# Twelve tables selected two at a time with ids spread by TensorE, and layer 1 between the units of the next gram

## The edit

Twelve tables are selected and 14 gathered. The first two are selected one by one, the rest in five pairs: one VectorE operation makes the one-hots of two tables. The ids of a step are spread over the partitions by a product on TensorE, out of which ScalarE copies them, in the place of a DMA. Gathered rows have a ring of two tiles. Turned groups pass through three banks behind the selection, gram units through three. Layer 1 of a tile stands in pieces between the gram units of the next tile, and layer 2 behind it. The weights of layer 1 lie where the one-hots were. Copies out of a bank keep the order of the samples, and the move of the picked pairs writes with a stride.

```diff
-SELECTED = 8
+SELECTED = 12
...
-    OB = 8
+    HT = 4
+    RB = 2
+    GB = 3
...
+    steps = [(0,)] + [(1,)] * (1 - S % 2) + [(i, i + 1) for i in range(2 - S % 2, S, 2)]
+    NSTEP = len(steps)
...
+    groups = [(t, q) for t in (0, 1) for q in range(NG)]
+    AFTER = [0] + [min(n + 1 + max(0, n - NSTEP + 2), 2 * NG - 1) for n in range(NSTEP - 1)] + [2 * NG - 1]
+    turns = groups + [moved(0)]
+    for t in range(1, T - 1):
+        turns += [(t + 1, 0), (t + 1, 1), moved(t), (t - 1, None)] + [(t + 1, q) for q in range(2, NG)]
+    turns += [(T - 2, None), moved(T - 1), (T - 1, 0, None), (T - 1, 1, None)]
...
+    bank_of = [4 + n % 2 if n < AFTER[-1] else 3 + (n - AFTER[-1]) % 3 for n in range(len(turns))]
...
+    def by_act(n):
+        return n < AFTER[-1] or (turns[n][-1] is not None and turns[n][1] % 2 == 0)
...
+        ids_i = sb("ids_i", [S, BP], i32)
+        ids_f = sb("ids_f", [S, BP], f32r)
...
-        rows = sb("rows", [P, T, M, P])
+        ident_r = sb("ident_r", [S, S], f32r)
+        rows = sb("rows", [P, RB, M, P])
         feats = sb("feats", [P, T, SB, Q, SLOT])
-        ids_bc = [sb(f"ids_bc{i}", [P, T * P], i32) for i in range(TB)]
-        tab_hi = [sb(f"tab_hi{i}", [P, CHUNKS, P], f32r) for i in range(2)]
-        tab_lo = [sb(f"tab_lo{i}", [P, CHUNKS, P], f32r) for i in range(2)]
-        onehots = sb("onehots", [RP, OB, T * P], f32r)
+        ids_bc = [sb(f"ids_bc{i}", [P, 2, BP]) for i in range(2)]
+        tab_hi = [sb(f"tab_hi{i}", [P, CHUNKS, P], f32r) for i in range(HT)]
+        tab_lo = [sb(f"tab_lo{i}", [P, CHUNKS, P], f32r) for i in range(HT)]
+        onehots = sb("onehots", [P, CHUNKS, 2, BP], f32r)
         stage = [sb(f"stage{i}", [P, CHUNKS * P]) for i in range(TB)]
-        distance = sb("distance", [P, T * P])
+        distance = sb("distance", [P, 2, BP])
...
+        spare = onehots[:].rearrange("p c e n -> p (c e n)")[:, 0:2 * (NK + 1) * H1]
+        w1_hi, w1_lo = (spare.rearrange("p (v k n) -> p v k n", v=2, n=H1)[:, v] for v in (0, 1))
...
+        banks = ctx.enter_context(nc.psum_tensor("banks", [P, 8, H1], f32))
+        l1_ps, l2_ps = banks[:, 6, :], banks[:, 7, :]
+        l2_last = banks[:, 2, :]
+        def bank(n, k):
+            return banks[:, 2 * (n % 2) + k, :]
+        def tr_ps(n):
+            return banks[:, bank_of[n], :].rearrange("p (c n) -> p c n", n=P)
+        def gram_ps(u):
+            return banks[:, u % GB, 0:HB * SLOT].rearrange("p (i g) -> p i g", g=SLOT)
...
-                    if i >= TB:
-                        sp.wait_ge(onehot_by_dve, (CHUNKS - 1) * (i - TB + 1))
-                        sp.wait_ge(onehot_by_act, i - TB + 1)
-                    sp.dma_start(ids_bc[i % TB][:], ids_rows[i, :].partition_broadcast(P)).then_inc(
-                        ids_bc_loaded[i % TB], 16)
...
+                    if t >= RB and m % Q == 0:
+                        pool.wait_ge(transposed, turns.index((t - RB, m // Q)) + 1)
                     nc.gpsimd.indirect_dma_start(
-                        out=rows[:, t, m, :], out_offset=None, in_=tables[m],
+                        out=rows[:, t % RB, m, :], out_offset=None, in_=tables[m],
                         in_offset=bass.IndirectOffsetOnAxis(ap=ids_sb[:, t, m:m + 1], axis=0),
                     ).then_inc(gathered[t][m // Q], 16)
...
+            def spread_ids(n):
+                if n == 0:
+                    pe.wait_ge(ids_float, 1)
+                    pe.wait_ge(ident_r_ready, 1)
+                else:
+                    pe.wait_ge(ids_copied, n)
+                for k, i in enumerate(steps[n]):
+                    last = nc.tensor.matmul(banks[:, 6 + k, :], ident_r[:, i:i + 1].to_broadcast([S, P]), ids_f[:],
+                                            start=True, stop=True)
+                last.then_inc(ids_spread, 1)
...
+            def select_pair(n):
+                pe.wait_ge(hi_ready, steps[n][1] + 1)
+                pe.wait_ge(lo_ready, steps[n][1] + 1)
+                if n >= 2:
+                    pe.wait_ge(selected_copied, n - 1)
+                for c in range(CHUNKS):
+                    if c < CHUNKS - 1:
+                        pe.wait_ge(onehot_by_dve, by_dve(n, c))
+                    else:
+                        pe.wait_ge(onehot_by_act, n + 1)
+                    for k, i in enumerate(steps[n]):
+                        for part in (0, 1):
+                            last = nc.tensor.matmul(bank(n, k), tab_part(i, part)[:, c, :], onehots[0:RP, c, k, :],
+                                                    start=(c == 0 and part == 0),
+                                                    stop=(c == CHUNKS - 1 and part == 1))
+                    last.then_inc(onehot_used, 1)
...
-                if u >= U:
-                    pe.wait_ge(picked_by_dve, u - U + 1)
+                    turned = [turns.index((t, q)) for q in range(NG)]
+                    pe.wait_ge(turn_by_act, max(act_turns(n + 1) for n in turned if by_act(n)))
+                    if t >= 1:
+                        pe.wait_ge(turn_by_dve, max(dve_turns(n + 1) for n in turned if not by_act(n)))
+                if u >= GB:
+                    pe.wait_ge(picked_by_dve, u - GB + 1)
...
-                        last = nc.tensor.matmul(tr_ps[n % 2][SLOT * j:SLOT * (j + 1), :, SB * s:SB * (s + 1)],
+                        last = nc.tensor.matmul(tr_ps(n)[SLOT * j:SLOT * (j + 1), :, s:P:Q],
...
-            warm_up()
-            for i in range(S):
-                select(i)
-                if 1 <= i <= NG:
-                    transpose_group(0, i - 1)
-            for q in range(S - 1, NG):
-                transpose_group(0, q)
-            transpose_group(1, 0)
-            transpose_group(1, 1)
+            warm_up(WARM // 2)
+            spread_ids(0)
+            spread_ids(1)
+            warm_up(WARM // 2)
+            for n in range(NSTEP):
+                if len(steps[n]) == 1:
+                    select_one(n)
+                else:
+                    select_pair(n)
+                if n + 2 < NSTEP:
+                    spread_ids(n + 2)
+                for t, q in turns_after(n):
+                    transpose_group(t, q)
             gram(0, 0)
             gram(0, 1)
-            transpose_group(1, 2)
+            transpose_group(1, NG - 1)
             gram(0, 2)
-            for q in range(3, NG):
-                transpose_group(1, q)
             gram(0, 3)
-            gram(1, 0)
+            layer1_dense(0)
             move_picked(0)
-            gram(1, 1)
-            layer1(0)
-            transpose_group(2, 0)
-            gram(1, 2)
-            transpose_hidden(0)
-            gram(1, 3)
-            transpose_group(2, 1)
-            layer2(0)
-            move_picked(1)
-            transpose_group(2, 2)
-            layer1(1, range(3, NG))
-            for t in range(2, T - 1):
+            for t in range(1, T):
                 gram(t, 0)
+                layer1_hi(t - 1, range(1, 3))
+                gram(t, 1)
+                layer1_hi(t - 1, range(3, NK + 1))
+                gram(t, 2)
+                layer1_lo(t - 1)
+                gram(t, 3)
+                if t == T - 1:
+                    break
+                transpose_group(t + 1, 0)
+                transpose_group(t + 1, 1)
+                move_picked(t)
                 transpose_hidden(t - 1)
-                gram(t, 1)
-                transpose_group(t + 1, 0)
-                gram(t, 2)
-                gram(t, 3)
-                transpose_group(t + 1, 1)
+                transpose_group(t + 1, 2)
+                layer1_dense(t)
+                for q in range(3, NG):
+                    transpose_group(t + 1, q)
                 layer2(t - 1)
-                move_picked(t)
-                transpose_group(t + 1, 2)
-                layer1(t, range(3, NG - 1) if t == T - 2 else range(3, NG))
-            transpose_group(T - 1, NG - 1)
             transpose_hidden(T - 2)
-            gram(T - 1, 0)
-            gram(T - 1, 1)
-            gram(T - 1, 2)
-            gram(T - 1, 3)
+            move_picked(T - 1)
+            last_layer1_dense()
+            last_layer1_hi(0)
+            last_layer1_lo(0)
+            last_layer1_hi(1)
+            last_transpose_hidden(0)
+            last_layer1_lo(1)
             layer2(T - 2)
-            move_picked(T - 1)
-            last_layer1(0)
-            last_layer1(1)
-            layer2_start(T - 1)
-            layer2_hi(T - 1, range(0, CH))
+            layer2_start(T - 1, l2_last[:, 0:H2])
...
+            def copy_ids(n):
+                act.wait_ge(ids_spread, n + 1)
+                if n >= 2:
+                    act.wait_ge(onehot_by_dve, by_dve(n - 2, CHUNKS - 2))
+                    act.wait_ge(onehot_by_act, n - 1)
+                nc.scalar.activation(ids_of(n), banks[:, 6:6 + len(steps[n]), :], ACT.Copy).then_inc(ids_copied, 1)
...
```

(188 more changed lines are left out.)

238 lines of the change are left out of this document (87 added, 151 removed).

## What the kernel has to compute

```python
e = jnp.stack([tbl_0[ids[:, 0]], ..., tbl_25[ids[:, 25]]], axis=1)     # 512 x 26 x 128
combined = jnp.concatenate([r_dense_features[:, None, :], e], axis=1)
interactions = jnp.einsum('bfd,bgd->bfg', combined, combined)
iu, ju = jnp.triu_indices(27, k=1)
z = interactions[:, iu, ju]                                            # 351 pairs
h = jnp.concatenate([z, r_dense_features], axis=1)
h = jnp.maximum(h @ W_top1 + b_top1, 0.0)                              # 479 -> 512
h = jnp.maximum(h @ W_top2 + b_top2, 0.0)                              # 512 -> 256
y = h @ W_top3
```

## Baseline

| what | value |
|---|---|
| time, median of 3 runs | 167.86 us (165.51 to 172.29) |
| profiled execution: its own time, its span | 168.25 us, 166.4 us |
| TensorE (PE) busy, matmuls | 94.8 us, 1519 |
| VectorE (DVE) busy | 53.0 us |
| ScalarE (ACT) busy | 55.0 us |
| GpSimd (POOL) busy in gathers | 77.8 us, 72 gathers |
| chain that ended last: "issue" | 38% of the span |
| DMA packets of kind "instruction" | 12, 0.20 MB |

### Profiler output for the unedited kernel

The page is one execution under the profiler, slowest core; times in us unless marked ns, Lnnn a source line. Parts: engine busy times, 40 slices in busy tenths (PEclk is TensorE's granted clock), DMA queues, the critical chain, the costliest instruction groups (busy, mean ns, idle before and its releaser), DMA issues.

```text
span 166.4 us, 3489 instructions
## 1 busy us (share of the span) xinstructions
PE 94.8 (57%) x1519; PEld 75.4 (45%) x1519; DVE 53.0 (32%) x114; ACT 55.0 (33%) x87; POOL 78.6 (47%) x79
## 2 busy tenths in 40 slices
PE   6685799988942111100000000169699988975993
PEld 6444487857831101000000000058588857854892
DVE  0639797979540000000000000012553351213312
ACT  8540979979960000000000000027531153332130
POOL 4787887888777777777777774000000000000000
PEclk9999999999995555555555555556999999999999
DMA  4999587898334211211211211000000000000000
GB/s 83 273 265 250 138 225 210 221 233 285 114 103 153 63 47 47 63 47 47 60 50 47 62 48 47 0 0 8 4 0 4 0 4 4 4 0 4 4 4 0
DMA packets 6019, 13.42 MB, mean 81 GB/s; under 512 B 1930, under 2 KB 2063, under 8 KB 6004
## 3 DMA queue, kind: packets, MB, share of 16 engines
q1 hardware_dynamic: 3700, 8.47, 18.7%
q0 software_dynamic: 2304, 4.72, 10.5%
HBM read 13.19 MB, written 0.00 MB: 79 GB/s over the span
## 4 chain that ended last, share of the span: by engine, by line
PE 44%; issue 38%; DMA 9%; SPq 4%; ACT 3%; DVE 1%; ACTq 0%; DVEq 0%
PE gram_ps L320 12%; DMA stage<-in_tbl 9%; PE gram_ps L281 9%; PE tr_ps L300 6%; PE tr_ps L333 2%; PE l_ps L398 2%; PE l_ps L363 2%; PE l_ps L364 2%; PE l_ps L370 1%; PE l_ps L399 1%; PE tr_ps L379 1%; PE l_ps L407 1%; SPq L221 1%; SPq L210 1%; DVE onehots L738 1%
## 5 line engine op out<-in xcount | busy, mean ns | idle before, releaser
L247 POOL DMA_INDIRECT rows<-in_tbl,ids_sb x72 | 77.8, 1081 | 22.8 <-issue 21.7
L320 PE MATMUL gram_ps<-feats 128*32 128x27 f32 x1024 | 20.0, 203 | 59.6 <-issue 59.4
L320 PEld LDWEIGHTS gram_ps<-feats 128*32 128x32 f32 x1024 | 15.8, 119 | 64.9 <-issue 64.3
L281 PE MATMUL gram_ps<-onehots,tab_hi 125*128 125x512 f32 x64 | 25.2, 409 | 5.6 <-DVE onehots L738 2.5
L756 DVE COPY_PREDICATED picked<-second_of,gram_ps 128x112 f32<-128x112 int32 x16 | 4.5, 280 | 74.1 <-ACT picked L603 74.0
L603 ACT ACTIVATE picked<-gram_ps 128x112 f32<-128x112 f32 x16 | 4.2, 263 | 71.0 <-remote 61.4
L738 DVE TENSOR_SCALAR onehots<-ids_bc,row_of 125x512 fp32r<-125x512 int32 x56 | 23.0, 483 | 3.6 <-DMA ids_bc<-in_ids_rows 3.6
L281 PE MATMUL gram_ps<-onehots,tab_lo 125*128 125x512 f32 x64 | 24.0, 392 | 0.1
L281 PEld LDWEIGHTS gram_ps<-onehots,tab_hi 125*128 125x128 f32 x64 | 11.9, 188 | 10.5 <-issue 3.3
L281 PEld LDWEIGHTS gram_ps<-onehots,tab_lo 125*128 125x128 f32 x64 | 12.0, 188 | 2.5 <-DVE tab_lo L728 0.4
L300 PE MATMUL tr_ps<-ident,rows 128*128 128x128 f32 x72 | 12.2, 299 | 0.9 <-DVE onehots L738 0.9
(11 more groups left out here) (83 smaller groups left out, 105.7 us busy)
## 6 DMA issues: line engine op xcount, KB each, us to landing
stage<-in_tbl SPq DMA_DIRECT2D x7, 448.0 KB
ids_bc<-in_ids_rows SPq DMA_DIRECT2D x8, 256.0 KB
stage<-in_w SPq DMA_DIRECT2D x3, 512.0 KB
rows<-in_tbl,ids_sb POOLq DMA_INDIRECT x72
stage<-in_tbl SPq DMA_DIRECT2D x2, 224.0 KB
stage<-in_tbl SPq DMA_DIRECT2D x7, 52.0 KB
dense_sb<-in_dense SPq DMA_DIRECT2D x1, 256.0 KB
stage<-in_w SPq DMA_DIRECT2D x1, 256.0 KB
```

What stands on the lines that cost most here:

```text
L247: nc.gpsimd.indirect_dma_start(out=rows[:, t, m, :], out_offset=None, in_=tables[m], in_offset=bass.IndirectOffsetOnAxis(ap=ids_sb[:, t, m ...
L281: last = nc.tensor.matmul(bank, tab_part(i, part)[:, c, :], onehot(CHUNKS * i + c), start=(n == 0), stop=(n == len(steps) - 1))
L320: last = nc.tensor.matmul(gram_ps[h][SLOT * s:SLOT * (s + 1), SLOT * i:SLOT * i + F], x, x[:, 0:F], start=True, stop=True)
```

## Timing with the edit

New time over old: 0.8212, so faster.

The changed kernel takes 138.92 us (median of 10 runs, 136.54 to 146.59); the kernel before, beside it, 168.81 us. The ratio, with disturbed runs left out (the undisturbed ones of the changed kernel took 136.54 to 137.95 us), is 0.8212, with a 95% interval of 0.8134 to 0.829. The profiled execution took 137.95 us and has a span of 136.1 us, 30.3 us less than the 166.4 us of before.

A forecast was written before the change was run, and what follows sets the result against it. Three stretches bound the kernel: selection, TensorE's trickle beside GpSimd's gathers, and 56.5 us of tiles. TensorE free at 90 + 48.5 = 138.5, about 2 us between span and time, less gram's gain: 139 us, range 124 to 152.

The forecast's parts named there:

- TensorE's small matmuls are starved while gathers are being issued: From 48.2 to 109.0 us, beside 72 gathers on GpSimd: TensorE records only 48 matmuls in 60.8 us, waiting for no other engine.
- the crawl: Stretch where TensorE starts few small products at a time, with unexplained gaps; the forecast's trickle, 48.2 to 109.0 us before.
- The gathers were to end near 85 us: On GpSimd: 16 of 72 gathers fewer, 20 us; end near 82 us, or near 85 with some holding at tile 3.
- TensorE was to be free near 90 us: Behind the last gather: TensorE runs freely near 90 us; before, some 8 us after the last gather began at 101.28.
- The longer selection costs nothing: Four more tables, 15 us of TensorE and 18 of VectorE: selection ends near 66 instead of 46 us, beside the gathers.
- Behind the release: From TensorE being free to the end: 48.5 us, with half of 8.5 idle filled and 3 to 4 more gained.
- The rival by which the crawl belongs to the instruction that TensorE has reached: Crawl independent of gathers: it keeps 61 us, selection adds 20, the tail gives 8 back: 180 us; no separate chance given.
- The rival in which the selection covers the gathers wholly: The trickle vanishes because selection covers the gathers: 66 + 52 + 5 = 123 us; no separate chance given.

## Afterwards

### Why the prediction was right

The time (138.92 us against 139) and the main cause were right. The cause is the number of gathers: with twelve tables in place of eight and nothing else changed, the kernel before took 144.55 us, 0.8615 of its time, and with eight tables the changed kernel took 160.8 us, 0.9624. Of the 30.3 us of span, the number of tables alone brings 23.9 us and all the rest of the change 6.4 us on top. Told by stretches, the last gather ends 15.3 us sooner (86.9 in place of 102.2 us), the time from there to the first move of picked pairs is 10.8 us shorter, and the tail behind that move 4.2 us.

That 138.92 and 139 agree so closely is in part luck: the profiled execution took 137.95 us, and the terms of the sum were off by more, as told below.

Point by point:

- "TensorE's small matmuls are starved while gathers are being issued": shown. With half the gathers left out and TensorE's instructions kept, the crawl ended at 59.7 us in place of 109.2 us, and the time was 120.0 us. It holds for indirect DMAs; with 36 of them replaced by plain DMAs of as many bytes from the same engine the kernel took 118.44 us. By what path a gather holds TensorE up is not known.
- The gathers were to end near 85 us, held some 3 us by the ring of two tiles of rows: they ended at 86.9 us, and GpSimd waited 4.38 us for the last group of tile 1.
- TensorE was to be free near 90 us: the last gap of the crawl ended at 87.3 us. I had added some 5 us behind the gathers, where before it was 7 us. In the changed kernel the ring's pause let TensorE do most of tile 0's gram between two gathers, and only 3.0 us lie between the last gather's end and the first move of picked pairs, where before there were 13.8 and with twelve tables alone 8.8.
- The longer selection costs nothing, because it lies beside the gathers: right, for it ended before they did, but its size was wrong. It ended at 74.2 and not at 66 us. The forecast counted the work alone, and the work put beside the gathers had gaps of its own. In the changed kernel with half the gathers left out the same selection ended at 61.2 us; 6.3 of these 13.0 us were there before the two kernels differed in their gathers, so at most some 7 us are owed to those left out.
- Behind the release, the moment at which TensorE is free, 48.5 us were to stand, with half of 8.5 us of idle time filled and 3 to 4 us gained by fewer turns and a gram partly done: 48.8 us were measured. From the first move to the end the tail went from 50.38 to 46.17 us; TensorE's idle time in it fell from 8.43 to 2.81 us, more than half, and its busy time rose by 1.4 us. With twelve tables and the old order the tail was 49.66 us, so what the change brings besides the tables is worth 3.5 us of it. The split of the gain was off: from the release (109.2 us before, 87.5 with twelve tables alone) to the end, the tables alone took away 2.2 us (57.2 to 55.0), and the rest of the change 6.2 us.

So two terms were off by 3 and 8 us: the release came 3 us sooner than forecast, and the selection ended 8 us later, which did not count because the gathers still ended last. The rival by which the crawl belongs to the instruction that TensorE has reached (180 us) is refuted by the kernel before with half the gathers: same instructions, 120.0 us. The rival in which the selection covers the gathers wholly (123 us) is what the changed kernel nears when they are halved: 120.4 us.

### What to carry to other kernels

When an engine crawls with nothing named that it waits for, look at what runs beside it, not at its own instructions, and take half of that away while the crawling engine's program stays as it is: one such run here moved the time from 167.6 to 120.0 us and showed on which engine's work the crawl hangs, though not by what path. Work that replaces indirect gathers can be nearly free where it stands beside the gathers that are left, and what counts is then when the last gather ends, not the busy time of the engines that took the work over. The next step for this kernel is fewer, or earlier, indirect gathers: with the last 28 of its 56 left out the span fell by 19.6 us (136.1 to 116.5), of which up to 6.3 us may have another reason.

### What the runs showed of the hardware that was not expected

- Beside indirect DMAs issued by GpSimd every 1.25 us, TensorE started its small gram products (128 x 32 weights, 27 columns) one to six at a time, 0.7 to 2.8 us apart, where it otherwise runs 64 of them in 0.8 to 1.1 us. Where the gram met the gathers, 24 to 39 of the products went through first, and the crawl ended 0.3 to 7 us behind the last gather.
- Beside plain DMAs of as many bytes from the same engine, one every 0.53 us (36 in 19.1 us), or beside as many from SyncE with GpSimd at memsets, nothing of that kind was seen behind the first 2 us.
- The large products of the selection mostly kept their 0.23 us beside gathers, but in the changed kernel there is a patch from 49 to 61 us (28 matmuls in 11.5 us). In its later part there are gaps about 1.4 us apart; in its earlier part, from 51.1 to 54.4 us, the granted clock was 0.50 and the products followed each other by 0.43 us. In the changed kernel with half the gathers left out TensorE was busy all through the selection from 20 us on, beside 18 gathers, so gathers do not always slow these products.
- During the crawl the granted clock was 0.52 before and 0.69 after; at 0.50, the lower of TensorE's two levels (1.2 GHz), the stretch behind the crawl of before still ran 68 matmuls in 3.0 us, so the clock is not the crawl.
- What passes between an indirect DMA and TensorE stays open. The Trainium skill ("Runtime: NRT & Kernel Launch", section "Instruction fetch mechanics") says that instructions come in blocks of 16 KiB, fetched ahead. The profiles agree on the size: 12 packets of the kind "instruction", 0.20 MB, in the kernel before and after alike. Of the kernel before, the profile shows these packets from 54.0 to 112.5 us:

```profile
DMA packets 1280, 2.62 MB, mean 45 GB/s; under 512 B 640, under 2 KB 640, under 8 KB 1280
q0 software_dynamic: 1280, 2.62, 15.6%
```

None of them is of the kind "instruction", neither in the crawl from 54.0 us on nor at its end (109.2 to 109.9 us), so it was not the arrival of a block that set TensorE free.
